# Two normed tiles ahead of the first projection, side work beside W1, later norms after Wo, softmax divisions elsewhere

**Profile.** The page is one execution under the profiler, slowest core; times in us unless marked ns, Lnnn a source line. Parts: engine busy times, 40 slices in busy tenths (PEclk is TensorE's granted clock), DMA queues, the critical chain, the costliest instruction groups (busy, mean ns, idle before and its releaser), DMA issues.

```text
span 6669.7 us, 84216 instructions; the slowest of 8 cores (6639.8 to 6669.7 us)
## 1 busy us (share of the span) xinstructions
PE 6117.1 (92%) x29104; PEld 2757.5 (41%) x29104; DVE 2565.2 (38%) x3569; ACT 3075.2 (46%) x4286; POOL 954.3 (14%) x1701
## 2 busy tenths in 40 slices
PE   2999999999999999999999999999999999967777
PEld 0444444444444444444444444444444444434433
DVE  5452156124623354316612561245332651241124
ACT  4662357244744366326724573437532663432220
POOL 0011211221022111211122102210221011100000
PEclk6999999999999999999999999999999999978888
DMA  5369954997399746985599648963798435758889
GB/s 135 56 82 122 123 78 64 122 125 92 48 121 132 103 64 95 122 118 70 73 123 127 83 60 119 128 93 56 111 130 116 61 51 86 144 153 285 283 297 329
DMA packets 273130, 797.45 MB, mean 120 GB/s; under 512 B 33872, under 2 KB 34128, under 8 KB 266064
## 3 DMA queue, kind: packets, MB, share of 16 engines
q0 software_dynamic: 201360, 545.63, 60.2%
q1 hardware_dynamic: 71360, 246.43, 11.1%
HBM read 1322.12 MB, written 216.66 MB: 231 GB/s over the span
## 4 chain that ended last, share of the span: by engine, by line
PE 75%; DVE 7%; ACT 6%; DMA 5%; issue 5%; SPq 0%; another core or an unknown queue 0%; DVEq 0%; ACTq 0%
PE pb L364 75%; DMA stream<-ewb 2%; DMA h<-ewb 2%; DVE stream L1140 1%; DVE stream L1136 1%; DVE stream L1261 1%; ACT h L925 1%; ACT yb L980 1%; DMA xb<-ximg 1%; ACT sq L847 1%; ACT L863 1%; ACT L980 0%; ACT h L928 0%; DVE h L1178 0%; SPq L587 0%
## 5 line engine op out<-in xcount | busy, mean ns | idle before, releaser
L364 PE MATMUL pb<-xb,ring 128*128 128x512 bf16 x14336 | 3143.6, 381 | 103.3 <-ACT h L958 53.5
L364 PE MATMUL pb<-h,ring 128*128 128x512 bf16 (+1 forms) x10752 | 2345.7, 385 | 55.0 <-DMA h<-ewb 33.5
L364 PEld LDWEIGHTS pb<-xb,ring 128*128 128x128 bf16 x14336 | 1403.9, 98 | 1833.1 <-issue 173.4
L364 PEld LDWEIGHTS pb<-h,ring 128*128 128x128 bf16 (+1 forms) x10752 | 1039.8, 100 | 1331.3 <-issue 134.2
L604 POOL DMA_DIRECT2D ring<-wblk x1312 | 766.9, 589 | 4897.9 <-PE pb L364 4816.4
L1261 DVE TENSOR_TENSOR stream<-stream,yb 128x1024 f32<-128x1024 f32 x256 | 313.3, 1224 | 2619.8 <-ACT yb L980 2619.8
L971 ACT ACTIVATE h<-pb,bias 128x512 bf16<-128x512 f32 x1024 | 699.2, 685 | 735.3 <-PE pb L364 733.5
L980 ACT ACTIVATE yb<-pb,bias 128x512 f32<-128x512 f32 x512 | 347.0, 684 | 1334.2 <-PE pb L364 1331.4
L882 ACT ACTIVATE xb<-stream,bias 128x512 bf16<-128x512 f32 x480 | 385.2, 809 | 93.0 <-DVE stream L1140 93.0
L364 PE MATMUL pb<-sq,ones 128*128 128x512 bf16 x360 | 122.8, 427 | 212.0 <-ACT sq L847 211.0
L1140 DVE TENSOR_TENSOR stream<-stream,mrstd 128x2048 f32<-128x2048 f32 x136 | 311.1, 2287 | 5.3
(11 more groups left out here) (122 smaller groups left out, 2897.6 us busy)
## 6 DMA issues: line engine op xcount, KB each, us to landing
ring<-wblk POOLq DMA_DIRECT2D x1312, 256.0 KB, 8.5
ewb<-ewblk POOLq DMA_DIRECT2D x384, 512.0 KB, 10.8
stream<-ewb SPq DMA_DIRECT2D x192, 512.0 KB, 9.2
h<-ewb SPq DMA_DIRECT2D x192, 512.0 KB, 8.9
stream<-ximg SPq DMA_DIRECT2D x4, 2048.0 KB, 69.4
y<-stream SPq DMA_DIRECT2D x8, 1024.0 KB, 6.3
xb<-ximg SPq DMA_DIRECT2D x3, 2048.0 KB, 19.1
h<-seimg SPq DMA_DIRECT2D x1, 4096.0 KB, 24.6
```

Source lines behind the costliest of these rows:

```text
L364: return te.matmul(out, w, x, start=start, stop=stop, skip_group_check=True)
```

**Old kernel.**

| | before |
|---|---|
| median of 3 runs | 6673.07 us (6668.24 to 7236.03) |
| the profiled execution: time, span | 6671.25 us, 6669.7 us |
| TensorE (PE) busy | 6117.1 us, 92% |
| ScalarE (ACT) busy | 3075.2 us, 46% |
| VectorE (DVE) busy | 2565.2 us, 38% |
| first 1/40 of the span: PE busy, granted clock | 2 tenths, 6 tenths |
| last 5/40: PE busy | 6 to 7 tenths |
| software DMA queue (weights, casts) | 545.63 MB, 60.2% of 16 engines |

**Task.**

```python
x1 = x + attn(layernorm(x))          # eight sublayers, below
y  = x1 + soft_moe(layernorm(x1))

# attn, for i in range(8): (16 heads of 64, D = 1024, F = 4096)
Q, Kf = elu(x @ Wq) + 1, elu(x @ Wk) + 1;  V = x @ Wv
KV, sumK = sum_tokens(Kf * V), sum_tokens(Kf)
att = Q * KV / (Q * sumK + 1e-6)
x = layernorm(gelu(att @ Wo) + x) * s1 + b1
x = layernorm(gelu(gelu(x @ W1) @ W2) + x) * s2 + b2

# soft_moe: 16 experts of 64 slots, F = 2048
se = (layernorm(slot_embeds) * g + b) * scale
logits = x @ se.T                               # 2048 x 1024
dispatch = softmax(logits, over tokens)
combine  = softmax(logits, over slots)
slots = dispatch.T @ x
eout = (gelu(slots @ Wg + bg) * (slots @ Wu + bu)) @ Wd + bd
y = combine @ eout
```

**Modification.** The norm of the slot embeddings (four pieces of 256 slots) and the bias terms (three pieces) leave the start and stand 26 units into the second W1 half of layers 0 to 6, with their loads and stores through the buffers YB, SQ, XP. Only tiles 0 and 1 are loaded and normed ahead of K, V, Q; tiles 2 and 3 are normed at the units where other layers have theirs. GpSimd starts the weight loads once tile 1 is there, and starts the casts of expert weights at the first Wo block. Wo's norms of tiles 2 and 3 become summed, with squares at units of W1; a summed tile's statistics come 40 matmuls after its last add, before 24. In the expert stage the divisions stand behind a "u" part of the list, or ahead of the transposes where none lies between.

```diff
-def summed(n):
-    return 0 < n < 2 * NSUB and n % 2 == 0
+def summed(n, t):
+    return 0 < n < 2 * NSUB and (n % 2 == 0 or t >= 2)
...
+for _t in (2, 3):
+    _k = 0 if _t == 2 else 8
+    for _p in range(4):
+        SQUARES.setdefault(_k + _p // 2, []).append((0, _t, _p))
+        SUMS.setdefault(_k + _p // 2, []).append((0, _t, _p))
+        STATS.setdefault(_k + 1 + _p // 2, []).append((0, _t, _p))
+    ROWS[_k + 3] = (0, _t)
+
+SIDE = {AT[("f", _i, 0, 2)] + 26: _i for _i in range(7)}
+BIAS_PIECES = ((0, 1024), (1024, 2048), (2048, 2560))
...
             _end = AT[(_kind, _i, 2 * _p + 1, _t)]
-            SQUARES.setdefault(_end + (_kind == "o"), []).append((_n, _t, _p))
-            if summed(_n):
+            if _kind == "o" and _t >= 2:
+                _end = AT[("f", _i, 0, 0)] + 10 * _t - 18 + 2 * _p
+            SQUARES.setdefault(_end + (_kind == "o" and _t < 2), []).append((_n, _t, _p))
+            if summed(_n, _t):
                 ADDS.setdefault(_end + 1, []).append((_n, _t, _p))
                 if _p == 3:
-                    STATS.setdefault(later(_end + 1, 24), []).append((_n, _t, _p))
+                    _sums = later(_end + 1, 24 if _kind == "o" and _t < 2 else 40)
+                    STATS.setdefault(_sums, []).append((_n, _t, _p))
...
+SCALES = {}
+_todo = []
+for _x in PARTS:
+    if _x[0] in "ab" and _x[2] == (3 if _x[0] == "a" else 1):
+        _todo.append(_x[:2])
+    elif _x[0] == "u":
+        SCALES[_x], _todo = _todo, []
+    elif _x[0] == "c" or _x[0] == "t" and _x[2] == 0:
+        _y = ("b" if _x[0] == "c" else "a", _x[1])
+        if _y in _todo:
+            SCALES[_x] = [_y]
+            _todo.remove(_y)
...
         def sync(sy):
+            for t in range(2):
+                sy.dma_start(out=ST3[:, :, t * T:(t + 1) * T], in_=XI3[:, :, t * T:(t + 1) * T]).then_inc(ld_x[t], 16)
+            sy.dma_start(out=BIAS[:], in_=bblob).then_inc(ld_b, 16)
+            for t in range(2, NT):
+                sy.dma_start(out=ST3[:, :, t * T:(t + 1) * T], in_=XI3[:, :, t * T:(t + 1) * T]).then_inc(ld_x[t], 16)
...
+            for i in range(7):
+                sy.wait_ge(v_r, residual_no(2 * i + 2, 1, 3) + 1)
+                if i < 4:
+                    sy.dma_start(out=SE3, in_=SEI3[:, :, i * Q:(i + 1) * Q]).then_inc(ld_sq, 16)
+                    sy.wait_ge(a_se, 12 * (i + 1))
+                    sy.dma_start(out=SEB3[:, :, i * Q:(i + 1) * Q], in_=SEQ3).then_inc(st_se, 16)
+                else:
+                    lo, hi = BIAS_PIECES[i - 4]
+                    sy.dma_start(out=RAW[:, 0:hi - lo], in_=bgimg[:, lo:hi]).then_inc(ld_sq, 16)
+                    sy.wait_ge(v_tab, 4 * (i - 3))
+                    sy.dma_start(out=bgb[:, lo:hi], in_=TAB[:, 0:hi - lo]).then_inc(st_bg, 16)
...
         def casts(b):
-            return min(EBLK, b * EBLK // BLOCK[("f", NSUB - 1, 0, 0)])
+            lo, hi = BLOCK[("o", 0, 0)], BLOCK[("f", NSUB - 1, 0, 0)]
+            return min(EBLK, max(0, b - lo) * EBLK // (hi - lo))
         def gpsimd(gp):
+            gp.wait_ge(ld_x[1], 16)
...
+        def pe_side(te, i):
+            if i < 4:
+                te.wait_ge(v_row, 2 * tile_no(2 * i + 2, 0) + 2)
+                te.wait_ge(a_se, 12 * i + 1)
+                for c in range(DC):
+                    mm(te, msq_bank(0)[:, 0:Q], ONES[:], SEQ3[:, c, :], c == 0, c == DC - 1)
+                te.wait_ge(v_se, 5 * i + 1)
+                for c in range(4):
+                    last = mm(te, mean_bank(0)[:, 0:Q], ONES[:], SEX3[:, c, :], c == 0, c == 3)
+                last.then_inc(p_se, 1)
...
         def pe_layers(te):
             te.wait_ge(v_one, 1)
-            for n, tiles in ((-1, 2), (0, NT)):
-                for t in range(tiles):
-                    for p in range(4):
-                        pe_stats(te, n, t, p)
+            for t in range(2):
+                for p in range(4):
+                    pe_stats(te, 0, t, p)
...
         def act_layers(ac):
+            for t in range(2):
+                ac.wait_ge(ld_x[t], 16)
+                for p in range(4):
+                    act_squares(ac, 0, t, p)
+                if t == 1:
+                    for c in range(DC):
+                        act_xb(ac, 0, 0, c)
+                act_mean2(ac, 0, t)
+                act_rstd(ac, 0, t)
+            for c in range(DC):
+                act_xb(ac, 0, 1, c)
...
+            def scales(x):
+                for kind, k in SCALES.get(x, ()):
+                    if kind == "a":
+                        scale_slots(k)
+                    else:
+                        scale_tokens(k)
...
                 elif kind == "t" and x[2] == 0:
-                    scale_slots(x[1])
+                    scales(x)
...
                 elif kind == "c":
                     k = x[1]
-                    scale_tokens(k)
+                    scales(x)
...
                     ve.tensor_tensor(SQ[:, x[2] * T:(x[2] + 1) * T], (MR if n % 2 else R)[:], bank[:, 0:T],
                                      ALU.mult).then_inc(v_gu, 1)
+                    scales(x)
```

More of the change, by code:

```diff
@@ L136, in tile_no @@
     if n >= LAST:
-        return 4 * LAST + 2 + END_TILES.index((n, t))
-    return 4 * n + t + (4 if n < 0 else 2)
+        return 4 * LAST + END_TILES.index((n, t))
+    return 4 * n + t
 def pair_no(n, t, p):
     if n >= LAST:
-        return 16 * LAST + 8 + END_PAIRS.index((n, t, p))
+        return 16 * LAST + END_PAIRS.index((n, t, p))
     if n > 0 and n % 2 == 0:
@@ L152, in residual_no @@
         return 16 * (n - 1) + (2 * p + t if t < 2 else 4 * t + p)
[L153 to L159, removed]
-def summed(n):
-    return 0 < n < 2 * NSUB and n % 2 == 0
+    return pair_no(n, t, p) - 16
+BANK_TILE = {r: r - 2 for r in range(2, 4 * LAST + 4)}
+BANK_TILE.update({4 * LAST + 4: 4 * LAST + 2, 4 * LAST + 5: 4 * LAST + 4, 4 * LAST + 6: 4 * LAST + 3,
+                  4 * LAST + 7: 4 * LAST + 6})
+def summed(n, t):
+    return 0 < n < 2 * NSUB and (n % 2 == 0 or t >= 2)
 def add_no(n, t, p):
-    return 12 * (n // 2 - 1) + 6 * (t // 2) + 2 * (p - 1) + t % 2
+    if n % 2:
+        return 18 * (n // 2) + 3 * (t - 2) + p - 1
+    return 18 * (n // 2 - 1) + 6 + 6 * (t // 2) + 2 * (p - 1) + t % 2
 def xs_no(n, t, p):
@@ L191 @@
 ROWS = {}
+SUMS = {}
+for _t in (2, 3):
[7 more added lines that the diff above has]
+BIAS_PIECES = ((0, 1024), (1024, 2048), (2048, 2560))
 _prev = -100
@@ L205 @@
         if _n < LAST or _t < 2:
-            _prev = max(_prev + 8, later(AT[(_kind, _i, 7, _t)] + summed(_n), 24))
+            _prev = max(_prev + 8, _sums if summed(_n, _t) else later(AT[(_kind, _i, 7, _t)], 24))
             ROWS[_prev] = (_n, _t)
@@ L364, in mm @@
             return te.matmul(out, w, x, start=start, stop=stop, skip_group_check=True)
-        ld_se, ld_b, ld_id, ld_fc, st_se = sem("ld_se"), sem("ld_b"), sem("ld_id"), sem("ld_fc"), sem("st_se")
+        ld_sq, ld_b, ld_id, ld_fc, st_se = sem("ld_sq"), sem("ld_b"), sem("ld_id"), sem("ld_fc"), sem("st_se")
         ld_x = [sem(f"ld_x{t}") for t in range(NT)]
@@ L370, in build_nc @@
         ld_r = [sem(f"ld_r{t}") for t in range(NT)]
-        ld_c, ld_s2, ld_bg, ld_bd, st_y = sem("ld_c"), sem("ld_s2"), sem("ld_bg"), sem("ld_bd"), sem("st_y")
+        ld_c, ld_s2, ld_bd, st_y = sem("ld_c"), sem("ld_s2"), sem("ld_bd"), sem("st_y")
+        v_se, a_se, p_se = sem("v_se"), sem("a_se"), sem("p_se")
         st_bg, ld_sel, st_x, ld_rx = sem("st_bg"), sem("ld_sel"), sem("st_x"), sem("ld_rx")
@@ L399, in h1 @@
             return HBF[:, fc * 1024 + (t % 2) * T: fc * 1024 + (t % 2) * T + T]
-        H3 = H[:, 0:DC * ES].rearrange("p (c s) -> p c s", c=DC)
         XBF3 = XBF.rearrange("p (c s) -> p c s", c=DC)
@@ L406, in tile_of @@
         def tile_of(n, t, lo, hi):
-            return (H3 if n < 0 else ST3)[:, lo:hi, t * T:(t + 1) * T]
+            return ST3[:, lo:hi, t * T:(t + 1) * T]
         def xpair(t, p):
@@ L443, in two @@
             return buf[:, j * 2 * T:(j + 1) * 2 * T].rearrange("p (c s) -> p c s", c=2)
-        FIRST = [(-1, 0), (-1, 1)] + [(0, t) for t in range(NT)]
+        SE3 = YB.ap().rearrange("p (c s) -> p c s", c=DC)
+        SEQ3 = SQ.ap().rearrange("p (c s) -> p c s", c=DC)
+        SEX3 = XP.ap().rearrange("p (c s) -> p c s", c=4)
+        SEI3 = seimg.rearrange("p (c s) -> p c s", c=DC)
+        SEB3 = seb.rearrange("p (c s) -> p c s", c=DC)
+        Q = T // 2
         YBB = YB.ap().bitcast(BF16)
@@ L453, in build_nc @@
         SEL = XP
-        TAB, RAW, REST = XB[:, 0:2560], XBF[:, 2048:4608], XBF[:, 4608:7168]
+        RAW, TAB = YB[:, 0:1024], YBB[:, 2048:3072]
         def half_bf(bank, k):
@@ L566, in sync @@
             sy.dma_start(out=x0_tile(3), in_=XI3[:, :, 3 * T:4 * T]).then_inc(ld_r[3], 16)
-            sy.wait_ge(st_se, 16)
+            sy.wait_ge(st_se, 64)
             sy.dma_start(out=HBF[:, HB_SE:HB_SE + DC * ES], in_=seb).then_inc(ld_s2, 16)
@@ L574, in sync @@
                 if b == ESLOT:
```

(110 more changed lines are left out.)

**Estimate beforehand.** The prediction took TensorE, busy for 92% of the span, to bound the kernel; 90 + 40 + 70 - 10 + 20 = 210 us off 6673 us gave 6463 us, so it expected 6460 us, between 6395 and 6545 us.

**Outcome.** The kernel now needs 2.4% less time.

| | before | after |
|---|---|---|
| median of the runs | 6670.65 us | 6508.61 us |
| ratio, 95% interval | | 0.9759 [0.9740, 0.9778] |
| span of the profiled execution | 6669.7 us (core 3) | 6505.9 us (core 0) |
| TensorE busy | 6117.1 us, 92% | 6039.2 us, 93% |
| ScalarE, VectorE busy | 3075.2, 2565.2 us | 3074.4, 2653.3 us |

162 us are gone, against 210 expected.

A forecast was written before the change was run, and what follows sets the result against it.

The forecast's parts named there:

- Start: Ahead of the first K matmul: norming only tiles 0 and 1 there gains 105 us, less 15 us charged: 90 us.
- Layers: Wo and W1: 160 fewer statistics matmuls give 40 us, shorter waits for squares and sums 70 of 105 us.
- where ScalarE has room: In W1: squares of tiles 2 and 3 move there from Wo, with no cost charged.
- these two terms: In the layers: 40 us for fewer statistics matmuls and 70 us for TensorE's shorter waits for squares and sums.
- Slot embeddings beside W1: In the layers: the slot embeddings' statistics give back about 10 us.
- Experts: Expert stage: scaling ahead of transposes removes most of 38.7 us of combine waits, weight loads take some back: 20 us.
- The rival, in-order engines standing before late loads: Side pieces, tiles 2 and 3: stops some 35 us per side piece, near 6720 us; chances 0.07 within 2%, 0.01 slower.

**Why the prediction was right in direction and 48 us too hopeful.**

The main cause of the 162 us is the start: the first K eviction came 105 us earlier (62.4 us for 167.3) and layer 0's K, V, Q took 19 us longer, 86 us net by the median core. The larger part of it is that the load and norm of the slot embeddings no longer stand ahead: tile 0's squares began at 19.9 us, for 88.8 us before. The other large part is Wo's norms of tiles 2 and 3, 50 us over eight layers. The expert stage gave 12 us. (The medians of the cores differ by 154 us in all, the slowest cores by 164 us.)

- **Start, 90 us expected: 86 measured, right in mechanism.** It was read from the 20.2 us that a tile's norm took in series. With all four tiles normed ahead of K the trace was 24 us longer: 41 us more up to the first K eviction, 20 us less in K, V, Q. So tiles 2 and 3 are about 21 of the 86 us, and the other 65 us are what else left the front. That fits the 69 us by which tile 0's squares began earlier. No run parts these 65 us: they hold the slot embeddings' load of 24.6 us, their norm with a stop of 13.6 us that the trace lays to another core or an unknown queue, the bias terms, and the new order of the loads. The forecast put the first K matmul of the kernel before at 165.6 us, but 32 had run from 135.0 us; steady ones began at 165.6 us, so the sum didn't suffer. The first tile landed at 18.6 us where 14 was expected, which changed little.
- **Layers: 40 us for fewer statistics matmuls and 70 of the 105 us that TensorE waited for squares and sums, with nothing charged for the work put into W1, "where ScalarE has room". That free move is the step that failed.** The first half of W1 became 55 us longer over the eight layers, about the whole miss. Room holds for the average and not for the place: the Ln and Exp of tile 3's norm, with two table loads, stood in ScalarE's order among tile 2's copies, so that once a layer TensorE waited 3.6 us for an eviction and ran the next 3.5 us at half clock. With tile 3's norm ten W1 units later that idle time was gone, the first half of W1 took 55 us less over the eight layers, and the median core's trace was 49 us shorter (6452 to 6503 us).
- **The 110 us of these two terms were met before that give-back, but partly by luck.** Wo became 102 us shorter over eight layers: 35 us of idle time, about 34 us for 160 matmuls of 0.215 us, and about 33 us of clock, which was 0.91 in Wo before and 0.98 after, and to which the forecast gave nothing. The second halves of W1 and W2 became 13 us shorter and K, V, Q of layers 1 to 7 became 5 us longer. Of the waits, 84 us vanished (squares 75.5 to 16.8 us, sums 30.0 to 4.4 us), but only about 38 us of waiting were saved outside the first half of W1: 35 us in Wo, 12 us in the second half of W1, and 9 us lost in K, V, Q, where 19 us of waits for sums went and those for evictions by ScalarE and VectorE grew by 28 us. With the 38 us of new waits in the first half of W1, nothing is left. So 84 us of vanished waits were no 70 us of saved time. With Wo's norms of tiles 2 and 3 put back as they were, and nothing else, the kernel took 6559 to 6570 us and the median core's trace was 55 us longer.
- **Slot embeddings beside W1, 10 us expected lost: 4 us, and covered.** In the four layers with slot pieces TensorE was busy 4.3 us longer in the second half of W1, for 48 more matmuls. The half still went from 468.0 to 466.2 us over the four layers, as 6.1 us of waits had gone from it: its statistics come 16 matmuls later.
- **Experts, 20 us expected: 12 measured, right in kind.** The waits for combine transposes fell from 38.7 to 11.2 us and 15.9 us came back as waits for weights. With the divisions put back the kernel took 6523 to 6535 us and the stage was 16 us longer.
- **The rival, in-order engines standing before late loads:** the forecast named stops of 35 us at each of the seven pieces of slot and bias work as the way to a slower kernel; none appeared, as the second half of W1 got no longer.

Two prices of this account can be held against the Trainium skill. The Trainium skill, "ScalarE: Activation LUTs", section "What ACT_TABLE_LOAD costs", gives about 1283 ns for a load and about 1380 ns more for a drain. The trace agrees with the load (1.28 us), but no drain is seen ahead of the Ln of tile 3's norm: the copy before it ends at 2493.36 us and the Ln behind it starts at 2494.68 us, 1.32 us in all. The measurement decides. The Trainium skill, "TensorE: Matmul & The Clock Gate", section "Wait — 56ns, not 53.3ns?", gives 215.7 ns from start to start of a matmul of 512 columns at 2.4 GHz; the trace agrees, with 110.0 us for the 64 units of 8 matmuls of a second half of W1 before, 0.215 us each.

**What to carry to other kernels.**

A wait that an engine shows for one product is only in part time to be saved while the producers set the stage's pace: here 84 us of such waits were worth about 38 us. Sum all the waits of the stage and ask which engine would be next. When work moves to a stage with room, lay the pieces out in the order of the in-order engine: what counts is the longest stretch between two evictions, set against the banks that the waiting engine can fill meanwhile. The order is worth as much as the work: Wo's norms of two tiles, summed on VectorE with their squares in W1, paid 50 us; with the squares and sums at Wo's own units, directly behind the evictions that they need, the kernel took 6688 us, 180 us more. How much of that is the order and how much a loaded VectorE isn't shown.

**What the runs showed of the hardware.**

A wait of 3.61 us cost more than itself: TensorE's granted clock was 0.96 over the wait, 0.55 over the next 3.5 us and 1.00 again after. In the kernel before, a wait of 4.5 us in Wo was followed by 5.9 us at 0.52, and behind one of 3.2 us the next 8 matmuls on data took 3.1 us, where 8 take 1.9 us at full pace. Waits of 1.6 and 1.9 us in the same stage of the kernel after were followed by matmuls at full pace. At 2.7 us both are found: the 8 matmuls behind such a wait at the begin of Wo took 2.9 us before and 1.9 us after. The clock's echo shows in the stage's mean in layer 3: 0.91 for Wo before, 1.00 after, 0.85 where Wo's sums stood in place.
